# A fused RWKV attention and feed-forward layer: the loop over the batches written out as 32 tiles

**Profile.** One profiled execution on the slowest core, in us unless ns is written; L12 is line 12 of the kernel. 1 busy time (PEld: TensorE's weight loads), 2 busy tenths in 40 slices (PEclk: granted clock), 3 DMA queues, 4 the chain that ended last, 5 costly groups with the idle time before them and its releaser, 6 DMA issues.

```text
span 1239.3 us, 19791 instructions
## 1 busy us (share of the span) xinstructions
PE 1159.7 (94%) x6433; PEld 721.3 (58%) x6466; DVE 1068.5 (86%) x1693; ACT 988.5 (80%) x1304; POOL 444.4 (36%) x684
## 2 busy tenths in 40 slices
PE   6499999999899999999999999999999999999874
PEld 2355666665556665666666555666656666655553
DVE  5898999999799998999989998899989999999642
ACT  4578888889878887888888888788978888898753
POOL 2202443433244341344343334434324443433222
PEclk9799999999999999999999999999999999999888
DMA  8010110111110111111011111011111101100000
GB/s 275 2 35 17 35 40 29 52 52 52 53 35 18 52 51 54 51 35 39 30 52 51 51 51 49 12 45 52 52 53 40 44 20 52 35 18 18 18 18 35
DMA packets 47091, 54.92 MB, mean 44 GB/s; under 512 B 3601, under 2 KB 38545, under 8 KB 46993
## 3 DMA queue, kind: packets, MB, share of 16 engines
q1 hardware_dynamic: 46992, 53.66, 14.2%
HBM read 36.88 MB, written 16.78 MB: 43 GB/s over the span
## 4 chain that ended last, share of the span: by engine, by line
PE 43%; issue 3%; DVE 2%; ACT 1%; POOL 1%; ACTq 0%; DVEq 0%; POOLq 0%
PE kvr_ps L284 12%; PE up_ps L339 5%; PE row_ps L355 5%; PE row_ps L359 4%; PE row_ps L357 4%; PE row_ps L305 4%; PE up_ps L337 4%; PE kvr_ps L315 2%; PE up_ps L294 1%; PE kvr_ps L324 1%; DVE e L692 0%; ACT u_hi L535 0%; ACT u L509 0%; DVE mixed L725 0%; DVE hist L664 0%
## 5 line engine op out<-in xcount | busy, mean ns | idle before, releaser
L284 PE MATMUL kvr_ps<-mixed,wkvr 128*128 128x512 f32 x768 | 352.3, 602 | 16.9 <-DVE mixed L725 10.0
L355 PE MATMUL row_ps<-w_hi,u_hi 128*128 128x257 f16 x1024 | 282.6, 276 | 6.9 <-DVE u_lo L737 6.2
L359 PE MATMUL row_ps<-w_hi,u_lo 128*128 128x257 f16 x1024 | 280.0, 273 | 0.0
L357 PE MATMUL row_ps<-w_lo,u_hi 128*128 128x256 f16 x1024 | 278.3, 272 | 0.0
L284 PEld LDWEIGHTS kvr_ps<-mixed,wkvr 128*128 128x128 f32 x768 | 142.2, 191 | 183.1 <-issue 164.3
L923 POOL TENSOR_TENSOR diff<-xT 128x1024 f32<-128x1024 f32 x32 | 60.6, 1895 | 463.3 <-DVE u_lo L737 442.6
L339 PE MATMUL up_ps<-hT_lo,w_tern 128*128 128x512 f16 x512 | 195.8, 382 | 7.1 <-DVE hT_lo L731 5.4
L509 ACT ACTIVATE u<-up_ps,b1f 128x512 f32<-128x512 f32 x256 | 168.4, 687 | 26.5 <-PE up_ps L339 24.7
L337 PE MATMUL up_ps<-hT_hi,w_tern 128*128 128x512 bf16 x479 | 183.1, 382 | 0.1
L737 DVE TENSOR_TENSOR u_lo<-u,u_hi 128x2048 f16<-128x2048 f32 x64 | 145.5, 2274 | 24.8 <-ACT u_hi L535 19.1
L305 PE MATMUL row_ps<-wo,rwkv 128*128 128x256 f32 x512 | 124.3, 399 | 28.4 <-DVE rwkv L708 18.2
(11 more groups left out here) (113 smaller groups left out, 1920.0 us busy)
## 6 DMA issues: line engine op xcount, KB each, us to landing
x_tok<-in_hidden SPq DMA_DIRECT2D x32, 512.0 KB, 3.5
out<-z_tok SPq DMA_DIRECT2D x32, 512.0 KB, 3.4
xT<-in_hidden_by_channel SPq DMA_DIRECT2D x48, 256.5 KB, 4.4
xT<-in_hidden_by_channel SPq DMA_DIRECT2D x16, 256.0 KB, 3.9
u<-in_L_ffn_w SPq DMA_DIRECT2D x1, 1024.0 KB, 8.5
usq<-in_L_ffn_w SPq DMA_DIRECT2D x1, 1024.0 KB, 11.5
wkvr<-in_L_attn_Wk SPq DMA_DIRECT2D x1, 256.0 KB, 2.9
wkvr<-in_L_attn_Wv SPq DMA_DIRECT2D x1, 256.0 KB, 3.5
```

Of the source, the lines that this page charges most:

```text
L284: m = pe.matmul(kvr_ps[:, w, :], wkvr[:, w, c, h * P:(h + 1) * P], mixed[:, w, c, :], start=(c == 0), stop=(c == KC - 1))
L355: pe.matmul(row_ps[:, q % 2, 0:H + 1], u_hi[:, f, t], w2_hi[:, f, :], start=(f == 0), stop=False)
L357: pe.matmul(row_ps[:, q % 2, 0:H], u_hi[:, f, t], w2_lo[:, f, :], start=False, stop=False)
L359: m = pe.matmul(row_ps[:, q % 2, 0:H + 1], u_lo[:, f, t], w2_hi[:, f, :], start=False, stop=(f == FC - 1))
```

**Old kernel.**

| | before |
|---|---|
| median of 3 executions | 1232.39 us (1230.41 to 1239.07) |
| the profiled execution | 1241.11 us, its span 1239.3 us |
| granted TensorE clock, mean | 0.977 of full speed |
| TensorE busy | 1159.7 us, 94% |
| VectorE busy | 1068.5 us, 86% |
| ScalarE busy | 988.5 us, 80% |
| GpSimd busy | 444.4 us, 36% |
| DMA, mean over the span | 44 GB/s |
| instructions in the profile | 19791 |

**Task.**

```python
# x: (8, 2048, 256) float32
shifted = pad(x, one step later in time)
k = (x*mk + shifted*(1-mk)) @ Wk;  v = (x*mv + shifted*(1-mv)) @ Wv
r = sigmoid((x*mr + shifted*(1-mr)) @ Wr)
# the recurrence over time, one for each channel
out_t = (e1*num + e2*v_t) / (e1*den + e2)       # running maximum mx kept beside num, den
x = layernorm(x + (r * out) @ Wo)
h = layernorm(x) @ ternary(w1).T + b1           # 256 -> 1024
h = layernorm(gelu(h)) @ ternary(w2).T + b2     # 1024 -> 256
x = layernorm(x + h)
```

**Modification.** The steps 5 to 28 of all five streams are written out as well. Each engine's stream then holds 35 steps in a row, with all waits against constants and all addresses fixed. What is computed, in which order, and on which waits, is the same.

```diff
         def here(i):
-            return not isinstance(i, int) or 0 <= i < NT
+            return 0 <= i < NT
 
         def later(i):
-            return not isinstance(i, int) or i > 0
+            return i > 0
 
         def at(i, n):
-            return isinstance(i, int) and i == n
+            return i == n
 
         def rounds(i, j, each):
-            return (i - j) // JT * each + each if isinstance(i, int) else (i - j) * (each // JT) + each
+            return (i - j) // JT * each + each
 
         def steps(run, eng):
-            for i in range(JT + 1):
-                run(i, i % JT)
-            with eng.Fori(1, B - 1) as b:
-                for j in range(1, JT + 1):
-                    run(b * JT + j, j % JT)
-            for i in range(NT - JT + 1, NT + 3):
+            for i in range(NT + 3):
                 run(i, i % JT)
...
-            for i in range(1, JT + 1):
-                step(i, i % JT, i // JT)
-            with sp.Fori(1, B - 1) as b:
-                for j in range(1, JT + 1):
-                    step(b * JT + j, j % JT, b if j < JT else b + 1)
-            for i in range(NT - JT + 1, NT + 3):
+            for i in range(1, NT + 3):
                 step(i, i % JT, i // JT)
             sp.wait_ge(st_out, 16 * NT)
```

**Predicted.** The prediction took TensorE to bound the kernel inside the loop. About 20 us lost at five backward jumps, 19.2 us by the whole, gave 1232.4 - 19 = 1213.4 us, told as 1214 us; range 1208 to 1226 us.

**After the run.** New time over old: 0.9891, so faster.

The kernel with all steps written out takes 1222.35 us (median of 6 executions, 1221.13 to 1223.44). The kernel before, run beside it and counted together with the three earlier executions, takes 1233.74 us (6 executions, 1230.41 to 1239.07). The ratio is 0.9891, with a 95% interval of 0.9863 to 0.9919: 11.4 us or 1.1% less (0.8% to 1.4% by the interval), inside the range forecast, 8 us above the likeliest value. The spread of the executions also shrank, from 8.7 to 2.3 us.

A forecast was written before the change was run, and what follows sets the result against it.

The forecast's parts named there:

- TensorE bounds the loop: Inside the loop: TensorE is busy 94% of the span, and the chain of waits is mostly its matmuls.
- looped code is fetched anew in each round: Instruction queues, all loops: looped code is already fetched each round; straight code should fetch the same amount, ahead of need.
- Five jumps at 3.99 us, about 20 us: TensorE's five backward jumps: each loses 2.04 us idle plus 1.95 us of slower matmuls, about 20 us for five.
- The priced jump: TensorE's backward jump at 771 us: 2.04 us idle, then sixteen L305 matmuls taking 5.40 us in place of 3.45 us.
- the slow block's share: Sixteen L305 matmuls right behind the jump at 771 us: 5.40 us in place of 3.45 us, 1.95 us lost.
- The check by the whole: The loop's 24 tiles: 876.0 us against 24 x 35.70 = 856.8 us undisturbed, so 19.2 us are lost.
- the sum by bytes: Instruction queues: 1.26 MB moved for 19791 executed instructions, 64 bytes each, so looped code is fetched anew each round.
- the last subtraction: Whole kernel: 1232.4 - 19 = 1213.4 us, told as 1214 us since some loss may fall again to small waits.
- I count nothing for the other engines: Register arithmetic and jumps of the other engines go as well, but those engines have slack: no gain counted.
- The rival of stalls in straight code: Straight code stalls TensorE at fetches, 4 us in every two of 24 tiles: 1261 us; slower by over 1%, chance 0.04.

**Why the prediction was right in its cause and too large in its size.**

The prediction was 1214 us (1208 to 1226), 18 us below the 1232.39 us that it started from; the kernel took 1222.35 us against 1233.74 us before, 11.4 us less.

**The main cause was right, and is shown.** The gain is the time that TensorE lost at the five backward jumps of its loop, where its next instructions had first to be brought. With TensorE's stream alone written out and the other four engines still looping the kernel took 1224.95 us; with TensorE alone in its loop it took 1239.6 us, as the kernel before beside it (1239.2 us). At most jumps of rounds of four tiles TensorE idles 2.0 to 3.3 us with nothing to wait for, and in 10 of the 12 cases of idling seen with rounds of four tiles the granted clock then fell to 1.2 GHz, so that the next sixteen matmuls took 5.2 to 6.7 us in place of 3.62 us. In the profile of before that is 10.2 us of idle time and 7.1 us of slower matmuls, of the 18.5 us that the 24 tiles took longer.

The prediction rested "TensorE bounds the loop" on the chain of waits between 189 and 773 us. That chain reaches back only to 613 us, so it says nothing of the time before; the pace says it, as a tile that meets no stall takes 35.7 us inside the loop and past it.

**The cause behind the jump is bringing the code, not the jump.** The prediction said that looped code is fetched anew in each round, and that straight code is fetched ahead of need. That holds for rounds of four tiles but not for every loop. With TensorE in rounds of one tile, 23 jumps, and the other engines written out, the kernel took 1222.19 us and with rounds of two tiles, 11 jumps, 1221.97 us: no loss, and TensorE's instruction queue moved 15 and 16 packets, against 51 in straight code. A tile's code is about 26 kB (the queue moved 0.62 MB over the 24 tiles from 189 to 1046 us of the kernel after), so rounds of 26 and 52 kB stay in the engine, and rounds of 104 kB (four tiles) mostly don't. In the profile of before, two packets lie on that queue in the 5 to 6 us before each block that TensorE idled for; before the block behind the one free jump, at which TensorE didn't idle, none lies there. The Trainium skill, page "Runtime: NRT & Kernel Launch", section "Instruction fetch mechanics", says that a taken branch whose target is not in the current window of two pages forces a fetch of the target page before execution can go on. With the fetch and the stall the traces agree, by these two packets and 2.0 to 3.3 us of idle time; with the size of the window they don't for TensorE, as the rounds of 52 kB show.

**"Five jumps at 3.99 us, about 20 us" was near only as a sum, and by luck.** In the profile that was read, four jumps cost 3.8 to 5.1 us each, 17.3 us in all, and the third of the five 0.65 us, since in the round behind it no instruction came for TensorE. The priced jump was the cheapest of the four, though the slow block's share of it was put 0.17 us too high, by setting the timeline's 5.40 us against the 3.45 us of the chain and not against the timeline's own 3.62 us. The check by the whole, 876.0 us for 24 tiles, mixed the two views as well; by the timeline it is 875.8 us. And the sum by bytes, 1.26 MB for 19791 executed instructions or 64 bytes each, came out by luck. Straight code has the same 64 bytes each (1.18 MB for 18417), because there each instruction is brought once. In the loop one round brought nothing, while the four rounds behind an idle time brought 9, 9, 9 and 10 packets for four tiles, where straight code brings 6 or 7: part of the code was brought more than once.

**The step that failed is the last subtraction, 1232.4 - 19 = 1213.4 us.** The 19 us were read from a profiled execution that took 1241.11 us, and were taken off a median of 1232.39 us. Without the loop's stalls six executions lie within 2.3 us, so an execution 9 us below the profiled one can't have lost as much at its jumps. Had the loss been taken off its own execution, the sum would have been 1241.1 - 19.2 = 1221.9 us; 1222.35 us was measured, and the profiled executions, 1241.11 and 1221.55 us, differ by 19.6 us. The term was mis-sized for the median: it is 11.4 us by the first six executions of before, not 19. Over later ones the median of before was 1239.2 us (19) and 1235.44 us (12), 16.9 and 13.1 us above the kernel after. The same kernel, run and profiled again, paid 4.75, 0, 2.45, 4.96 and 5.96 us of idle time and slower matmuls at its five jumps, so the price of a jump is drawn anew in each execution, and the stable number is the time without jumps.

**"I count nothing for the other engines" was a small miss.** With TensorE written out, the loops of the other four are worth 1224.95 - 1222.35 = 2.6 us, about 0.5 us at each of their jumps. With TensorE looped as well they add this only where TensorE doesn't idle: behind the free jump of before the tile took 36.35 us, with the other engines written out 35.67 us. Behind the jumps with idle time it took 37.48 us, the 35.70 us of a tile and the 1.78 us of the slow block, so nothing is left for the others. Why their jumps cost half a microsecond stays open.

**The rival of stalls in straight code did not come.** The prediction put 1261 us on one stall in every two tiles. In the kernel after, the list of waits has none above 0.3 us for TensorE's matmuls between 300 and 1060 us, and the 24 tiles took 35.72 us each.

What stays open: why one round in six is held though its neighbours of the same size are not, where between 52 and 104 kB the limit lies, what sets the length of an idle time between 2.0 and 3.3 us, and why the clock falls behind some idle times and not behind others.

**What to carry to other kernels.**

Look in the timeline at the first instruction of each round of a loop: idle time named "issue", often followed by slow matmuls, is the sign of code that has to be brought. Where that engine bounds the kernel, write a long loop out, or make its round short enough for the engine to hold; for TensorE here two tiles (52 kB of instructions) were held and cost nothing, four mostly were not, and nothing between was measured. And take a loss read in a profile off the time of that same execution, above all when the executions of the kernel before spread by more than those of others do.

**What was not expected of the hardware.**

- Short rounds of TensorE's loop, with more jumps, were faster: 23 jumps 1222.19 us, 11 jumps 1221.97 us, 5 jumps 1233.74 to 1240.7 us, 2 jumps 1227.72 us.
- In each of three profiles with rounds of four tiles exactly one jump in five was free: the third, the second and the second. The Trainium skill, page "Runtime: NRT & Kernel Launch", section "Instruction fetch mechanics", gives TensorE an instruction memory of 128 KiB. The runs fit it at both ends, with 52 kB held and 208 kB at neither jump; rounds of 104 kB, though smaller than that memory, were held at one jump in five, so the size alone doesn't explain them. The same section of the Trainium skill also says that only two blocks of 16 KiB are held; the round of two tiles is larger than that, and TensorE neither idled at its jumps nor had instructions brought while it looped, so for TensorE the measurement speaks against it.
- An idle time of 2.04 us was enough for the clock to fall in one case, and 2.58 us was not in another. The length of the gap alone does not decide.
